# Layer 0 in eight PSUM banks for three pairs instead of two, with products of zeros ahead of it and x on two queues

## The edit

`WIDE` goes from 2 to 3. GpSimd first clears part of `kvrg[0]`; TensorE then has a new stream 7 of 44 products, 128x128 by 128x128, of these zeros into bank 5, 30 of them at the very head of its order and the rest between its first steps, and waits for them ahead of layer 0's second use (the first that writes banks 4 and 5). The first group's x is loaded by two queues, one half by SyncE's and the other by ScalarE's. All four orders of `TURNS` are new (only the head of TensorE's is shown).

```diff
+IDLE = 44
+
-WIDE = 2
+WIDE = 3
...
     tensor=(
-        (0, 1), (6, 2), (0, 2), (1, 2), (6, 1), (1, 1), (0, 1), (1, 1), (6, 1), (2, 2), (1, 1), (2, 2), (1, 3), (2, 2), (1, 2), (3, 2), (2, 2),
...
+        (7, 30), (6, 1), (7, 6), (6, 1), (7, 2), (0, 2), (7, 4), (1, 1), (7, 2), (6, 1), (1, 1), (0, 1), (1, 1), (0, 1), (1, 1), (2, 2), (6, 1),
...
+        idle_p, idle_mm = new_sem("idle_p"), new_sem("idle_mm")
...
-            def samples(g, dst, src, signal, swapped=False):
-                for r, o in pairs_of(g, src, swapped):
+            def samples(g, dst, src, signal, swapped=False, halves=slice(0, 2)):
+                for r, o in pairs_of(g, src, swapped)[halves]:
...
-            samples(0, x_n, x, ld_x[0])
+            samples(0, x_n, x, ld_x[0], halves=slice(0, 1))
...
+            def idle_products():
+
+                pe.wait_ge(idle_p, 1)
+                for _ in range(IDLE):
+                    mm(bank[5][:, 0:P], kvrg[0][:, 0, 0, 0:P], kvrg[0][:, 0, 1, 0:P], start=True, stop=True).then_inc(idle_mm, 1)
+                    yield
...
+                    if u == 1:
+                        pe.wait_ge(idle_mm, IDLE)
...
-            in_turns((l0_fold(), l0_scores(), l0_turn(), l0_values(), main(0), main(1), l0_means()), TURNS["tensor"])
+            in_turns((l0_fold(), l0_scores(), l0_turn(), l0_values(), main(0), main(1), l0_means(), idle_products()), TURNS["tensor"])
...
+            act.dma_start(x_n[D0:P, 0:PAIRS, :], x[0:G].rearrange("(p b) l c -> b l p c", b=2)[1]).then_inc(ld_x[0], 16)
             act.dma_start(fold_w[:, 0:N_QK], wts_d[:, 0:N_QK]).then_inc(ld_qk, 16)
...
+            pool.memset(kvrg[0][:, 0], 0.0).then_inc(idle_p, 1)
             pool.memset(nhalf[:], -0.5)
```

More of the change, by code:

```diff
@@ L108 @@
     tensor=(
[12 rows of a table removed]
[12 rows of a table added]
     ),
     scalar=(
[8 rows of a table removed]
[8 rows of a table added]
     ),
     gpsimd=(
-        (0, 1), (1, 7), (0, 1), (1, 29), (2, 1), (1, 2), (2, 2), (1, 4), (2, 2), (1, 1), (2, 1), (1, 21), (2, 1), (3, 7), (2, 6), (3, 1), (2, 2),
-        (3, 1), (2, 4), (3, 5), (2, 1), (3, 2), (2, 1), (3, 6),
+        (0, 1), (1, 24), (0, 1), (1, 27), (2, 1), (1, 5), (2, 1), (1, 2), (2, 1), (1, 1), (2, 1), (1, 2), (2, 2), (1, 3), (3, 7), (2, 1), (3, 1),
+        (2, 2), (3, 2), (2, 4), (3, 4), (2, 2), (3, 2), (2, 4), (3, 4), (2, 2), (3, 2),
     ),
     vector=(
[12 rows of a table removed]
[11 rows of a table added]
     ),
```

## The program it belongs to

```python
def _L0_xattn_ref(input, context, gamma, beta, Wq, bq, Wkv, bkv, Wo, bo):
    mu = jnp.mean(input, axis=(1, 2), keepdims=True)
    var = jnp.var(input, axis=(1, 2), keepdims=True)
    xn = (input - mu) * jax.lax.rsqrt(var + EPS)
    xn = xn * gamma[None, :, None] + beta[None, :, None]
    q = jnp.einsum('oc,ncs->nos', Wq, xn) + bq[None, :, None]
    kv = jnp.einsum('od,nds->nos', Wkv, context) + bkv[None, :, None]
    ...
    att = jax.nn.softmax(jnp.einsum('nhqc,nhkc->nhqk', q * scale, k * scale), axis=-1)
    y = jnp.einsum('nhqk,nhkc->nhqc', att, v)
    ...
    return input + out
...
    x = _L0_xattn_ref(x, ctx_2048, ...)
    x = _L1_xattn_ref(x, ctx_2048, 0, ...)
    x = _L2_xattn_ref(x, ctx_2048, mask_1x1xSxS2_fc1, mask_Bx1xSxS2_ff1, ...)
    x = _L3_xattn_ref(x, ctx_2048, ...)
```

## Baseline

| what | value |
|---|---|
| time, median of 3 runs | 350.29 us (350.09 to 350.52) |
| the profiled execution: its own time | 351.08 us |
| its span on the slowest core (core 3) | 349.3 us |
| PE busy | 304.7 us (87%), 2430 matmul records |
| DVE busy | 218.4 us (63%) |
| ACT busy | 179.6 us (51%) |
| POOL busy | 123.0 us (35%) |
| chain that ended last, by engine | PE 66%, DVE 16%, ACT 7%, issue 6%, DMA 2% |

### Profiler output for the unedited kernel

One profiled execution on the slowest core, in us unless ns is written; L12 is line 12 of the kernel. 1 busy time (PEld: TensorE's weight loads), 2 busy tenths in 40 slices (PEclk: granted clock), 3 DMA queues, 4 the chain that ended last, 5 costly groups with the idle time before them and its releaser, 6 DMA issues.

```text
span 349.3 us, 6455 instructions; the slowest of 8 cores (344.3 to 349.3 us)
## 1 busy us (share of the span) xinstructions
PE 304.7 (87%) x2430; PEld 223.1 (64%) x2430; DVE 218.4 (63%) x489; ACT 179.6 (51%) x488; POOL 123.0 (35%) x128
## 2 busy tenths in 40 slices
PE   2698999999799999999986999976798679797893
PEld 2575676676447777755554678835576557586781
DVE  1456655643756368989765559998758975484103
ACT  2059788877567566636932344426134444363342
POOL 6035644554353734242430430051027711450200
PEclk9999999999999999999998999996999989999998
DMA  8998920000000000000000000000000000000001
GB/s 174 280 286 221 339 65 3 1 2 0 2 0 2 2 2 0 2 0 3 0 3 0 0 2 0 2 2 0 3 0 2 3 0 2 2 0 2 0 0 63
DMA packets 6511, 12.82 MB, mean 37 GB/s; under 512 B 3408, under 2 KB 5584, under 8 KB 5968
## 3 DMA queue, kind: packets, MB, share of 16 engines
q1 hardware_dynamic: 6192, 11.96, 12.2%
q10 hardware_dynamic: 288, 0.44, 0.5%
HBM read 11.87 MB, written 0.52 MB: 35 GB/s over the span
## 4 chain that ended last, share of the span: by engine, by line
PE 66%; DVE 16%; ACT 7%; issue 6%; DMA 2%; SPq 1%; POOL 1%; DVEq 0%; ACTq 0%; POOLq 0%
PE psum L476 10%; PE psum L499 9%; PE psum L517 8%; PE psum L534 6%; PE psum L540 5%; PE psum L788 4%; PE psum L795 3%; PE psum L642 3%; ACT p L883 3%; DVE av L1350 2%; PE psum L470 2%; PE psum L482 2%; DMA fold_w<-in_wts_dram 2%; PE psum L757 2%; PE psum L528 1%
## 5 line engine op out<-in xcount | busy, mean ns | idle before, releaser
L1086 POOL TENSOR_TENSOR p<-p,rs 128x512 f32<-128x512 f32 x64 | 66.5, 1059 | 89.3 <-DVE rs L1250 89.3
L883 ACT ACTIVATE p<-psum,nm 128x256 f32<-128x256 f32 x128 | 59.2, 478 | 21.2 <-DVE nm L1242 16.3
L1242 DVE TENSOR_REDUCE nm<-psum 128x2 f32<-128x512 f32 x64 | 41.7, 679 | 27.8 <-PE psum L476 27.5
L499 PE MATMUL psum<-wts,p 128*128 128x128 f32 x256 | 39.0, 285 | 2.1 <-ACT pt L840 2.1
L499 PEld LDWEIGHTS psum<-wts,p 128*128 128x128 f32 x256 | 28.7, 144 | 16.9 <-issue 12.5
L476 PE MATMUL psum<-c_n,q 64*128 64x256 f32 x128 | 38.1, 424 | 1.2 <-ACT q L865 0.9
L476 PE MATMUL psum<-c_w,q 64*128 64x256 f32 x128 | 37.9, 423 | 0.6 <-ACT p L883 0.5
L840 ACT ACTIVATE pt<-psum 128x512 f32<-128x512 f32 x48 | 28.1, 602 | 19.3 <-PE psum L499 19.2
L517 PE MATMUL psum<-pt,v 128*64 128x256 f32 x256 | 31.6, 386 | 0.0
L476 PEld LDWEIGHTS psum<-c_n,q 64*128 64x128 f32 x128 | 23.2, 199 | 6.3 <-ACT q L865 2.2
L883 ACT ACTIVATION_READ_ACCUMULATOR p<-psum,nm 128x1 f32 x128 | 26.8, 210 | 0.0
(11 more groups left out here) (202 smaller groups left out, 604.9 us busy)
## 6 DMA issues: line engine op xcount, KB each, us to landing
wts<-in_wts_dram SPq DMA_DIRECT2D x1, 3072.0 KB, 19.0
wts<-in_wts_dram SPq DMA_DIRECT2D x1, 2240.0 KB, 16.4
wts<-in_wts_dram SPq DMA_DIRECT2D x1, 1664.0 KB, 8.6
wts<-in_wts_dram SPq DMA_DIRECT2D x1, 1536.0 KB, 10.4
x_n<-in_x_dram SPq DMA_DIRECT2D x4, 128.0 KB, 5.2
c_n<-in_ctx_dram SPq DMA_DIRECT2D x4, 128.0 KB, 4.7
c_w<-in_ctx_dram SPq DMA_DIRECT2D x4, 128.0 KB, 4.9
out_dram<-xh SPq DMA_DIRECT2D x2, 256.0 KB, 2.2
```

The costliest lines, as they stand in the source:

```text
L499: last = tr(turn_bank(i)[:, kt * C + qt * P:kt * C + (qt + 1) * P], p0[:, i % 4, qt, kt * P:(kt + 1) * P], ident)
L883: last = A(p0[:, i % 4, qt, :], use_banks(u)[e][:, qt * C:(qt + 1) * C], ACT.Exp, bias=nm0[:, i % 8, qt:qt + 1], accum_out=rs0[:, i % 8, q ...
L1086: GT(p, p, rs0[:, i % 8].unsqueeze(2).to_broadcast([P, 2, C]), ALU.mult).then_inc(l0_div, 1)
L1242: V.tensor_reduce(nm0[:, i % 8, :], two(use_banks(u)[e]), AX, ALU.max, negate=True).then_inc(l0_max, 1)
```

## Measured

Change in run time: +3.9%.

The changed kernel takes 364.07 us (median; 363.83 to 367.6) where the kernel before takes 350.19 (with one run more than the table's 350.29): ratio 1.039, 95% interval 1.037 to 1.041. It is 14 us slower. Some executions of every kernel here show a lower clock on cores of one die and take longer; the medians include them, the ratios leave them out. In the profiled executions the spans of its cores run from 357.7 to 362.0 us, those of before from 344.3 to 349.3, and all eight cores show a lower mean granted clock of TensorE: 0.947 to 0.957 in place of 0.972 to 0.983.

The account below looks back on a forecast made before the run. TensorE was taken to bound the kernel from 20 to 182 us, then to share it with DVE. Terms: 350.3 - 3.5 (head) - 1 (new orders; the third wide pair cancels) = 346 us, range 340.5 to 351.5.

Parts of the forecast that it names:

- TensorE and DVE share the rest: From 182 us, when main(1) begins: PE fills about 83%, DVE 73%, and the chain changes between them.
- The head: Start of layer 0: zero products raise TensorE's rate; 6 - 1.5 (late start) - 1 (softmax cap) = about 3.5 us gained.
- The second queue for x: Loading x at the start: gains nothing, as the mean waits for PE.
- The third wide pair: Layer 0: fills about 1.5 us idle, loses 1.6 us by moving 10 us of products; these cancel.
- the prediction's own formula: Cost of main(0) products moved from a 96% filled stretch to an 83% one: 10 x (1/0.83 - 1/0.96) = 1.6 us.
- The strongest way to the other side: Tail: main(0) and main(1) meet in DVE stretches, PE fills 79%, costing 6 us or more, ending at 353; slower 0.19.

Follow-up runs that it names:

- two refits of the orders: The changed kernel with TURNS fitted anew to the busy times of before: orders behind layer 0 alone, 374.29 us; all four orders, 371.47 us.
- the refitted tail: The changed kernel with only the orders behind layer 0 fitted anew to the busy times of before: 374.29 us, ratio 1.067.

## Looking back

### Why the prediction was wrong

**The main cause.** The kernel became 14 us slower, 350.19 to 364.07 us, because eight banks for a third pair of layer 0 forbid `main(0)` to start before that pair is through, and because TensorE then runs behind layer 0 at a lower clock (mean 0.91, before 0.95). The second step of `main(0)` starts at 129.0 us in place of 91.4, right behind the third pair (127.7). `main(0)` and `main(1)` then pass their DVE-bound recurrences, their attentions and their MLPs together: the groups end their recurrences 10 us apart in place of 68. Layer 0 ends 18.2 us sooner (163.4 us, not 181.6), but what follows takes 30.9 us more (198.6 us, not 167.7). With eight banks for two pairs only and `main(0)` still held until the third, in the changed kernel's orders behind layer 0, the kernel took 371.26 us; with the same banks and the early start, 349.69. The late start with its orders thus costs 21.6 us, and the wide third pair, with the orders inside layer 0 that use it, gives 7.2 of them back. How the 21.6 us divide between the start as such and the orders that go with it was not separated; two refits of the orders took 371 and 374 us, with the groups 11 us apart in both. Counted by TensorE's busy and idle time, as shown below, some 10 of the 14 us are the same products lasting longer and 4 are added idle time; zero weights in the MLPs alone took 5.6 of them back.

**TensorE bounds the kernel in layer 0, and TensorE and DVE share the rest.** Right. In the changed kernel PE is busy for 135.7 of the 143.4 us from 20 us to the end of layer 0; behind it PE is busy for 165.7 of 198.6 us and DVE for 135.5.

**The head: products at half rate, 6 us to gain, 1.5 us late, 1 us capped by softmax, 3.5 us net.** The mechanism was right, the size was not. The head is the zero products, x on two queues and the new start of TensorE's order. With it alone and all else as before, the same way through layer 0's first products took 14.6 us in place of 18.3, so 3.8 us were gained where 6 - 1 = 5 was put; it began 2.1 us later and not 1.5. The trace kept 1.6 us of it to the end of layer 0, and the time fell from 350.19 to 349.69 us. The terms were taken from products alone, while TensorE also waits there for ScalarE's exponentials (twice, 0.55 and 0.70 us) and has zero products between its real steps; how much each of these took was not measured.

**The second queue for x gains nothing.** Borne out as far as the trace goes: with the head alone DVE's statistics begin at 4.1 us in place of 6.8, and the mean on TensorE still waits behind the zero products until 10.8.

**The third wide pair fills 1.5 us of idle time and moves 10 us of products to a worse filled stretch for 1.6 us, so that both cancel.** This is the step that failed. Three terms were wrong, and they show best beside the kernel with the head alone, whose profiled span is 347.8 us where the changed kernel's is 362.0. The moved work is twice as large: from 20 us to the end of layer 0 PE is busy for 154.8 us there and for 135.7 in the changed kernel, so 19 us of products moved, not 10. By the prediction's own formula they cost 19 x (1/0.82 - 1/0.97) = 3.6 us, and the idle time that was added came to 3.9. Layer 0 alone was not filled better but worse, 7.7 us idle in place of 5.2; fewer products of `main(0)` are there to fill its gaps. And the clock was taken as given. It is not: the changed kernel's mean behind layer 0 is 0.91, with the head alone it is 0.95. PE's busy time there grew by 29.4 us (136.3 to 165.7). Moved products are 19.1 of them, and the other 10.3 are an estimate of how much longer the same products lasted. The 14.2 us between the two spans are then 10.3 us of longer products, 2.5 of more idle time in layer 0 and 1.4 of more idle time behind it. The largest term is the one that the prediction put at nothing. Another execution of the changed kernel agrees: one core kept a mean clock of 0.983 and took 352.4 us, 3 to 8 us above the cores of before, where the others had 0.947 to 0.970 and took 355.9 to 362.5.

**What the clock cost was measured in its largest piece.** Two MLPs on end keep TensorE busy for 31.7 to 32.5 of the 32.5 us from 317.5 to 350 on all eight cores, at a granted clock of 0.82 to 0.83, where before the last MLP ran at 1.00. In the middle of that stretch it is 0.81:

```profile
330.00:340.00 10.00, 10.00 (x40) 8.48 (x39) 0.76 (x2) 1.63 (x4) 0.00 (x0) 0.81 0.01 2
```

With the MLP's weights set to zero by GpSimd in place of being loaded, and every product kept, the clock there was 1.00 and the kernel took 358.44 us: 5.6 us of the 13.9 are this stretch's clock, and 8.3 us remain without it. The Trainium skill, "TensorE: Matmul & The Clock Gate", Part 1: The HAM clock gate, describes a peak-current limiter that grants 13/16 of the clock to a whole die once three of its cores run dense products, and that all-zero operands don't trip. The traces agree in the level, 0.81, and in the zeros, of which only the weights were made here. They differ on the whole die: in the changed kernel without its head cores 2 and 3 had 1.00 from 325 to 345 us, busy throughout, and cores 0 and 1 of the same die 0.81. The rest of the clock's loss no run took apart. From 218 to 317.5 us the mean is 0.91: it falls to about half, the lower level of 1.2 GHz, in short spells (0.53 from 230 to 235 us, after PE was busy for 4.8 of 10 us from 210 to 220), as it also does in the kernel before (0.50 from 240 to 245 us). From 350 to 362 us it is 0.70.

**The strongest way to the other side: the groups meet on DVE, PE fills only 79%, 353 us.** It named the right event and the wrong cost. The groups did meet, but PE was busy for 83% of the tail, as before; what the estimate lacked was the lower clock, and the kernel ended 11 us beyond it.

### What to carry to other kernels

A change that speeds up an early phase by delaying the first stage of a later one has to be priced by what is left to do when the early phase ends: cut both traces at that event and compare the busy time behind it, not the share. Work that only moved has left the early phase too, so what counts is the rest: products that last longer, and idle time added on either side. Two groups whose stages have different limits (DVE in one, TensorE in another) are worth keeping apart; here 68 us of distance spread one group's MLP over the other's gaps, and 10 us put both MLPs on end. And put a term for the granted clock into the sum where a change lines up dense products on all cores.

### What the runs showed of the hardware

- The granted clock depends on what stands next to what and on the operands: in the changed kernel it was 0.83 over the 32 us of its two MLPs, and 1.00 in the same instructions with zero weights. In the changed kernel without its head, cores 2 and 3 went through the same 20 us of dense products at 1.00 and the other six at 0.81. Layer 0 keeps PE 97% busy for 161.6 us at 1.00 in the kernel before, on 64-row products and transposes.
- In one execution of the kernel with the refitted tail, cores with a mean clock of 0.96 took 360 to 361 us and cores with 0.89 took 371 to 372.
- The clock column said 1.00 over the first 20 us, while the same eight records took 2.08 us at 13.64 and 1.13 at 31.98. Only durations showed the lower level there. In the changed kernel they took 1.14 us at 15.37 us; there TensorE had been busy from 1.32 us on, mostly with zero products.
